# A recurrence's step cut from 128 contraction rows to 64, with A times the input made for 128 steps at once

**Profile.** How to read it: one execution, slowest core, us unless ns; L and a number is a source line. 1 busy time by engine, 2 the same in 40 slices (tenths; PEclk the granted TensorE clock), 3 DMA queues, 4 the chain that set the end, 5 groups by cost and what they waited for, 6 DMA issues and landing times.

```text
span 499.9 us, 9581 instructions; the slowest of 8 cores (496.6 to 499.9 us)
## 1 busy us (share of the span) xinstructions
PE 452.6 (91%) x3780; PEld 253.3 (51%) x3780; DVE 193.1 (39%) x575; ACT 156.5 (31%) x629; POOL 28.2 (6%) x60
## 2 busy tenths in 40 slices
PE   0388999999999999999999999999978889889996
PEld 0143455554445554445545554456545534447885
DVE  2545244432241620242513144512464783443632
ACT  1012325422335233335222623372333015123220
POOL 2207300000000000000000000000000000000000
PEclk9998999999999999999999999999999999979999
DMA  4493300300100020100020002000000100000000
GB/s 116 88 247 127 96 1 1 71 12 0 33 1 1 17 63 1 34 1 1 16 49 1 2 17 49 0 2 1 17 17 2 31 1 1 1 2 1 0 7 7
DMA packets 24388, 14.23 MB, mean 28 GB/s; under 512 B 20786, under 2 KB 23346, under 8 KB 24082
## 3 DMA queue, kind: packets, MB, share of 16 engines
q1 hardware_dynamic: 24056, 12.89, 10.0%
q10 hardware_dynamic: 288, 0.73, 0.5%
HBM read 10.19 MB, written 3.42 MB: 27 GB/s over the span
## 4 chain that ended last, share of the span: by engine, by line
PE 81%; DVE 8%; issue 5%; ACT 4%; DMA 1%; POOL 1%; DVEq 0%; POOLq 0%; ACTq 0%
PE bank L882 78%; DVE negmax L1476 2%; ACT L1267 1%; DMA context<-in_context 1%; ACT probs L1246 1%; POOL rstd L866 1%; PE bank L1117 1%; PE bank L914 1%; DVE stats L1335 1%; PE bank L1132 1%; DVE normed L1349 0%; PE bank L1201 0%; ACT L1246 0%; DVE parts L1295 0%; DVE normedT L1387 0%
## 5 line engine op out<-in xcount | busy, mean ns | idle before, releaser
L882 PE MATMUL bank<-warm_columns,warm_weights 128*128 128x128 bf16 (+2 forms) x1012 | 245.6, 311 | 3.0 <-ACT probs L1246 2.2
L882 PEld LDWEIGHTS bank<-states_and_inputs,params 128*65 128x65 f32 x1022 | 100.3, 135 | 127.0 <-ACT states_and_inputs L1267 117.1
L1267 ACT ACTIVATE states_and_inputs<-bank 64x1 f32<-64x1 f32 x511 | 83.9, 164 | 199.8 <-PE bank L882 199.8
L882 PE MATMUL bank<-states_and_inputs,params 128*65 128x1 f32 x1022 | 140.5, 206 | 0.9 <-ACT states_and_inputs L1267 0.6
L882 PEld LDWEIGHTS bank<-warm_columns,warm_weights 128*128 128x128 bf16 x1012 | 90.1, 113 | 14.8 <-issue 5.5
L1476 DVE TENSOR_REDUCE negmax<-bank 128x2 f32<-128x320 f32 (+4 forms) x100 | 53.4, 549 | 67.8 <-PE bank L882 67.5
L1246 ACT ACTIVATE probs<-bank 128x512 f32<-128x512 f32 x64 | 37.1, 596 | 30.5 <-PE bank L882 29.8
L866 POOL TENSOR_TENSOR rstd<-rstd 128x1 f32<-128x1 f32 (+2 forms) x19 | 11.3, 592 | 415.9 <-DVE rstd L1340 415.9
L882 PE MATMUL bank<-L_queries,L_keys 102*128 102x128 bf16 (+4 forms) x224 | 23.8, 250 | 2.0 <-DVE L_queries L1431 1.6
L882 PE MATMUL bank<-L_keys,L_queries 96*128 96x160 bf16 (+2 forms) x96 | 24.4, 330 | 1.0 <-DVE negmax L1476 0.7
L882 PEld LDWEIGHTS bank<-L_queries,L_keys 102*128 102x128 bf16 (+4 forms) x224 | 17.8, 127 | 9.4 <-issue 2.7
(11 more groups left out here) (170 smaller groups left out, 422.1 us busy)
## 6 DMA issues: line engine op xcount, KB each, us to landing
params<-in_params SPq DMA_DIRECT2D x1, 2125.0 KB, 16.9
parts_dram<-parts SPq DMA_DIRECT2D x10, 192.0 KB, 2.2
params<-in_params SPq DMA_DIRECT2D x1, 1670.0 KB, 11.4
L2S_keys<-parts_dram SPq DMA_DIRECT2D x8, 96.0 KB
parts_dram<-parts SPq DMA_DIRECT2D x3, 240.0 KB, 2.5
consts<-in_consts SPq DMA_DIRECT2D x1, 672.0 KB, 17.8
parts_dram<-parts SPq DMA_DIRECT2D x1, 576.0 KB, 3.2
L_queries<-parts_dram SPq DMA_DIRECT2D x1, 576.0 KB
```

Of the source, the lines that this page charges most:

```text
L882: return nc.tensor.matmul(out, lhsT, rhs, start=start, stop=stop, skip_group_check=True)
L1267: nc.scalar.activation(ZU[0:S, t:t + 1], SCAN[0:S, t:t + 1], ACT.Silu).then_inc(silu_ready, 1)
```

**Starting point.**

| what | value |
|---|---|
| time, median of 3 | 503.29 us |
| profiled execution, its own time | 502.05 us |
| span of its slowest core | 499.9 us |
| spans of all cores | 496.6 to 499.9 us |
| granted TensorE clock, by core | 0.990 to 0.997 |
| PE busy, PEld busy | 452.6 us (91%), 253.3 us (51%) |
| ScalarE busy, VectorE busy | 156.5 us (31%), 193.1 us (39%) |
| recurrence, first load to last silu | 44.6 to 362.9 us |

**Task.**

```python
U = (xn @ W_in.T + b_in) @ Bmat

def step(s, u_t):
    s = jax.nn.silu(s @ A.T) + u_t
    return (s, s)
_, states = jax.lax.scan(step, jnp.zeros((builder_state.shape[0], S), U.dtype), U.transpose(1, 0, 2))
ssm_out = jnp.einsum('tbs,sh->bth', states, Cmat)
x = residual + ssm_out
```

**Patch.** The input u moves to partitions 0 to 63 and the silu parts to partitions 64 to 127, whose 512 columns are first set to zero. At step 1 and at each multiple of 128 one product with all 128 rows is made for the next columns (127 or 128) of the scan's bank; the silu rows of those columns are zero then, so it leaves A times u there. Each step's product then reads the 64 silu rows alone and adds to its column. The wait for the new block of u moves one step earlier.

```diff
-                    done(name, ZU[0:S, 0:1], 0.0)
+                    done(name, ZU[S:128, :], 0.0)
...
-                    mm(G0[S:128, 0:n * C], P("L0bmat"), UH[:, first * C:(first + n) * C]).then_inc(g0_full, 1)
+                    mm(G0[0:S, 0:n * C], P("L0bmat"), UH[:, first * C:(first + n) * C]).then_inc(g0_full, 1)
...
-                    if t % C == 1:
+                    if t == 1 or t % C == 0:
                         pe.wait_ge(g0_free, st.g0)
...
-                    mm(SCAN[0:AC, t:t + 1], P("L0aa"), ZU[:, t - 1:t]).then_inc(y_ready, 1)
+                    if t == 1 or t % C == 0:
+                        first = t // C * C
+                        n = min(C, T - 1 - first)
+                        mm(SCAN[0:AC, first + 1:first + 1 + n], P("L0aa"), ZU[:, first:first + n], start=t == 1)
+                    mm(SCAN[0:AC, t:t + 1], P("L0aa")[S:128, :], ZU[S:128, t - 1:t], start=False).then_inc(y_ready, 1)
...
-                    nc.scalar.activation(ZU[0:S, t:t + 1], SCAN[0:S, t:t + 1], ACT.Silu).then_inc(silu_ready, 1)
+                    nc.scalar.activation(ZU[S:128, t:t + 1], SCAN[0:S, t:t + 1], ACT.Silu).then_inc(silu_ready, 1)
...
-                    nc.vector.tensor_copy(ZU[S:128, first * C:(first + n) * C], G0[S:128, 0:n * C]).then_inc(g0_free, 1)
+                    nc.vector.tensor_copy(ZU[0:S, first * C:(first + n) * C], G0[0:S, 0:n * C]).then_inc(g0_free, 1)
```

**Forecast.** The prediction took a 0.53 us ring of load, product and silu to bound each step; 36 us of late loads on 330 steps, less slack on 181 others, made about 27 us more, or 530 us, range 487 to 550.

**After the run.** Slower: a run takes 15.9% more time than it did.

The changed kernel takes 582.26 us (median of 4 runs, 578.59 to 583.92), the kernel before 502.3 us on the same chip: 1.159 times as long, 95% interval 1.152 to 1.166, or 80 us more. In the trace of the kernel before no core is at half clock in the recurrence behind its first 48 us; its other spells, of 7 us at most, lie behind the recurrence, near 440 us and at the end.

The account below looks back on a forecast made before the run.

Parts of the forecast that it names:

- the 330 steps with 640 columns of filler: Recurrence steps with the most filler: each forecast 0.11 us longer through late filler and a late next load, 36 us together.
- this overlap: At the next step's load: forecast to come 0.07 us before the filler ends, at 203.00 in place of 202.89.
- the 181 other steps: Remaining recurrence steps: said to have some slack; half given back for a possibly shorter product, about 27 us in all.
- the sum: Whole kernel: 36 us on the 330 steps, less what the 181 others give back, about 27 us more, or 530 us.
- the serialisation: In each recurrence step: 64-row products and 128-row filler wait for each other twice, about 27 us in all.
- The way to a faster kernel: Recurrence: filler still overlaps, 0.31 us shrinks a tenth, 511 steps save about 16 us, ending at 489 us; faster: chance 0.38.
- The four wide products: Added 128-row products for the next columns of the scan's bank: about 0.4 us each, 1.6 us in all.

**Why the prediction was right on the direction and wrong on the size.**

**Main cause.** A product of 64 rows and a product of 128 rows hardly overlap on TensorE: in the trace each starts only some 0.07 us before the modelled end of the other. With the step's product put back to 128 rows, and all else of the change kept, the kernel took 502.55 us instead of 582.26 us. That one cause has two effects: about 32 us on every core, as the undisturbed ones spanned 529 to 530 us against 497 to 500 us before, and up to 47 us more on a core that is at half clock for part of the recurrence, where the same step takes 0.95 us in place of 0.58 us.

**Direction.** The prediction said that the filler (the products that only keep TensorE busy) would wait for the step's product, and the next step for the filler, twice in each step, and that the kernel would most likely get slower. That held. With the filler cut to the same 64 rows a step at full clock was back at 0.53 us, so it is the alternation that costs and not the product. The Trainium skill (TensorE: Matmul & The Clock Gate, Part 3, The mechanism) lists that a weight load overlaps a running matmul only where their row groups differ, though it also names a background weight buffer as a way. In the run with 64-row filler both had the same 64 rows, and the filler's load came 0.09 us behind the step's, while the step's product still ran for 0.19 us; in the changed kernel, with unlike rows, it came 0.21 us behind. The measurement decides against the first of the two as a condition.

**The size of a step.** The prediction gave 0.11 us to each of the 330 steps with 640 columns of filler, 36 us; measured were 0.05 us (0.58 against 0.53), some 18 us. The filler starts 0.07 us before the step's product ends, not at its end: the prediction had this overlap at the next step's load alone, and it holds on both sides. For the 181 other steps the sum took 9 us off, for slack and a product that may be shorter; no row gave that figure. Measured on a core at full clock, they took 13 us more: a step with 256 columns and a float32 product of another layer (two matmuls in the profile) took 0.64 us (317.22 to 317.86 on core 0), where the same step took 0.53 us before. The two errors nearly cancel, by luck: 27 us were forecast for the serialisation, and a core at full clock spans some 32 us more. That such a core spans 530 us is not the forecast of 530 us come true, since a span is some 2 us shorter than the time of its execution.

**The step that failed.** The sum priced every step at the full clock that the trace of before shows, 0.99 and more, and took it for a given. It is not given: four of eight cores in the profiled execution were at 1.2 GHz for stretches of 58 to 75 us of the recurrence, and in another execution all eight had a mean clock below 0.95. As the kernel ends with its slowest core, one core with two such stretches is enough: 576.5 us against 530.0 us. The range, up to 550 us, had no room for it.

**What was set against it.** The way to a faster kernel, a shorter product with 64 rows fewer, fell flat: from the step's load to the silu it is 0.32 us with 64 rows, next to filler of 64 or of 128 rows, and 0.31 us with 128 in the kernel before. The four wide products, put at 1.6 us, do not show: the run with them and 128-row steps stood at 1.001 times the kernel before (0.9989 to 1.0031).

**What stays open.** Why the clock is lost is narrowed, not settled. The traces tell its fall from its return. It falls in other kernels too: in the kernel before, cores are at half clock shortly ahead of the recurrence and come back within two steps of it; with 128-row steps and the rest of the change kept, the clock fell on two cores in the middle of the recurrence and came back after 15 and 5 steps. In the changed kernel six cores had it back by their first step. The two that walked into the recurrence at half clock stayed there for 70 steps, and three falls near 321 and 348 us lasted 58 steps, each until a dense run of attention products. These three falls came 1 to 2 us behind a pause in which TensorE waited for VectorE; the kernel before has the same pauses and kept the clock there. So what the 64-row steps are seen to take away is the return.

A longer step alone does not do it: the kernel before with a silu slower by 0.06 us had the same 0.58 us step and the same filler, kept the clock and took 522.76 us, though its step at half clock was 0.69 us and not 0.95 us. More filler does not cure it: with 768 columns in the changed kernel five of eight cores fell. And unlike rows are not the only way: with 64 columns of filler less, the kernel before lost the clock on one core in three of four executions. That the rows which a product uses count, and not only its columns, fits the changed kernel with 64-row filler, whose cores sat at a mean clock of 0.65 to 0.68. Whether in the changed kernel it is the step's halved rows or the time that passes between the layouts was not separated.

**What to carry to other kernels.**

Before a small product is cut to fewer rows, look at what stands beside it: where it alternates with products of full height, the zeros or stacked rows that it drags along are cheaper than the change of layout, 0.53 against 0.58 us a step here. Where filler stands to hold the clock, a change that stops it from overlapping can have a second price at the lower clock, 0.95 us a step here, so work out the step at both levels and take the worst core, since one core of eight sets the time. Read the granted clock of every core before the busy shares: PE stood at 99 to 100% in the stretches that lost most. And look at how long a spell at half clock lasts, not only at whether there is one.

**What the runs showed that was not expected.**

At half clock the serialisation costs far more than twice as much: the step grew from 0.67 to 0.95 us by 0.28 us, against 0.05 us at full clock. At full clock the next step's load comes 0.11 us behind the silu's end in place of 0.06 us, at half clock 0.38 us behind it, so the silu hides much less of TensorE's own row of products there. On core 6 the half clock lasted through 70 steps, from ahead of the recurrence to 115 us, and ended in a dense run of attention products; the kernel before leaves the same spell within two steps of the recurrence. And filler with half the rows, beside the 64-row steps, did not hold the clock at the same columns and the same 0.53 us step: 655.44 us against 502.47 us.
